# Selecting each row's last edge by three bfloat16 matmuls on split values instead of one f32 matmul, in a graph kernel on Trainium2

## What was changed

After the scan and the transpose back, ScalarE copies the value in PSUM to bfloat16 (the high part), VectorE subtracts this part from PSUM in place, ScalarE copies the rest to bfloat16 (the middle part), and VectorE subtracts again and writes the low part. The three parts add up to the f32 value. `OL` becomes bfloat16, and three bfloat16 matmuls per block accumulate in the same PSUM tile in place of one f32 matmul. They, and the row maxima behind them, come one group later. The copies and `OL` have four buffers in place of three.

```diff
--- before.py
+++ after.py
@@ -614,6 +614,7 @@
         above_mean, last_h1_ready = sem("above_mean"), sem("last_h1_ready")
         NG = 6
         BACK = (3, 4, 7)
+        DEEP = 4
         SIZES = [Q] * ((NB - 6) // Q) + [Q // 2] * ((NB - 2 - (NB - 6) // Q * Q) // 2)
         SIZES += [1] * (NB - sum(SIZES))
         GROUPS = [(sum(SIZES[:g]), w) for g, w in enumerate(SIZES)]
@@ -626,18 +627,19 @@
 
         old_lines = G[:, :, :].rearrange("p b w -> p (b w)")
         part_of = lambda at, n: old_lines[:, at * Q * P:(at + n) * Q * P]
-        assert (NG + 6) * Q * P <= RING * WX
+        assert (NG + 9) * Q * P <= RING * WX and DEEP == 4
         G1 = part_of(0, NG).rearrange("p (g q d) -> p g q d", g=NG, q=Q)
         S = part_of(NG, 3).rearrange("p (g e) -> p g e", g=3)
-        Sb = part_of(NG + 3, 3).rearrange("p (g e) -> p g e", g=3)
+        Sb = part_of(NG + 3, 6).bitcast(BF16).rearrange("p (g a e) -> p g a e", g=DEEP, a=3)
         rows_out = OQ[:, 0:T, :]
-        OL = OQ[:, T:T + 3 * Q, :].rearrange("p (g q) d -> p g q d", g=3)
+        OL = OQ[:, T:T + 2 * Q, :].rearrange("p b d -> p (b d)").bitcast(BF16).rearrange("p (g q d) -> p g q d", g=DEEP, q=Q)
         onesf = OQ[:, T + 3 * Q, :]
         pl = OQ[:, T + 3 * Q + 1, :]
         found = [sem(f"g1_in{b}") for b in range(NG)]
+        high_ready, rest_ready, middle_ready, low_ready = sem("high_ready"), sem("rest_ready"), sem("middle_ready"), sem("low_ready")
         ones_ready, miss_read, miss_done, tr_done = sem("ones_ready"), sem("miss_read"), sem("miss_done"), sem("tr_done")
-        scan_done, back_done, sb_ready, ol_ready, pool_done, pool_used, out_ready, stored = (
-            sem("scan_done"), sem("back_done"), sem("sb_ready"), sem("ol_ready"), sem("pool_done"), sem("pool_used"),
+        scan_done, back_done, ol_ready, pool_done, pool_used, out_ready, stored = (
+            sem("scan_done"), sem("back_done"), sem("ol_ready"), sem("pool_done"), sem("pool_used"),
             sem("out_ready"), sem("stored"))
 
         def line_of(g, q):
@@ -1033,11 +1035,14 @@
             h1_out(NBT - 1)
 
             for g, (n0, w) in enumerate(GROUPS):
+                back = ps[:, BACK[g % 3], 0:w * P]
 
                 act.wait_ge(back_done, g + 1)
-                if g >= 3:
-                    act.wait_ge(pool_done, ends_to(sum(GROUPS[g - 3]) - 1))
-                nc.scalar.copy(Sb[:, g % 3, 0:w * P], ps[:, BACK[g % 3], 0:w * P]).then_inc(sb_ready, 1)
+                if g >= DEEP:
+                    act.wait_ge(pool_done, ends_to(sum(GROUPS[g - DEEP]) - 1))
+                nc.scalar.copy(Sb[:, g % DEEP, 0, 0:w * P], back).then_inc(high_ready, 1)
+                act.wait_ge(rest_ready, g + 1)
+                nc.scalar.copy(Sb[:, g % DEEP, 1, 0:w * P], back).then_inc(middle_ready, 1)
 
         @block.tensor
         def _(pe):
@@ -1263,7 +1268,7 @@
             pe.wait_ge(keep_copied, 2)
             pe.wait_ge(words_summed, T)
             pe.wait_ge(sel_read, NBT)
-            for s in range(len(GROUPS) + 2):
+            for s in range(len(GROUPS) + 3):
                 if s < len(GROUPS):
                     g, (n0, w) = s, GROUPS[s]
 
@@ -1281,13 +1286,14 @@
                     g, (n0, w) = s - 1, GROUPS[s - 1]
                     pe.wait_ge(scan_done, g + 1)
                     if g >= 3:
-                        pe.wait_ge(sb_ready, g - 2)
+                        pe.wait_ge(low_ready, g - 2)
                     for q in range(w):
                         last = nc.tensor.transpose(ps[:, BACK[g % 3], q * P:(q + 1) * P], S[:, g % 3, q * P:(q + 1) * P], ident[:, :])
                     last.then_inc(back_done, 1)
-                if 0 <= s - 2 < len(GROUPS):
-                    g, (n0, w) = s - 2, GROUPS[s - 2]
-                    pe.wait_ge(sb_ready, g + 1)
+                if 0 <= s - 3 < len(GROUPS):
+                    g, (n0, w) = s - 3, GROUPS[s - 3]
+                    pe.wait_ge(middle_ready, g + 1)
+                    pe.wait_ge(low_ready, g + 1)
                     pe.wait_ge(ol_ready, g + 1)
                     for q in range(w):
                         m = n0 + q
@@ -1295,8 +1301,9 @@
 
                         if m in FIRSTB and i >= 2:
                             pe.wait_ge(pool_used, i - 1)
-                        last = nc.tensor.matmul(ps[:, 5 + i % 2, 0:P], OL[:, g % 3, q, :], Sb[:, g % 3, q * P:(q + 1) * P],
-                                                start=(m in FIRSTB), stop=(m in LASTB))
+                        for a in range(3):
+                            last = nc.tensor.matmul(ps[:, 5 + i % 2, 0:P], OL[:, g % DEEP, q, :], Sb[:, g % DEEP, a, q * P:(q + 1) * P],
+                                                    start=(m in FIRSTB and a == 0), stop=(m in LASTB and a == 2))
                         if m in ENDS:
                             last.then_inc(pool_done, 1)
 
@@ -1805,14 +1812,26 @@
                     V.tensor_tensor_scan(S[:, g % 3, 0:w * P], flags[:, n0 * P:(n0 + w) * P], ps[:, g % 3, 0:w * P], start, ALU.mult, ALU.max
                                          ).then_inc(scan_done, 1)
 
-                    if g >= 3:
-                        dve.wait_ge(pool_done, ends_to(sum(GROUPS[g - 3]) - 1))
+                if 0 <= s - 2 < len(GROUPS):
+                    g, (n0, w) = s - 2, GROUPS[s - 2]
+                    dve.wait_ge(middle_ready, g + 1)
+                    V.tensor_tensor(Sb[:, g % DEEP, 2, 0:w * P], ps[:, BACK[g % 3], 0:w * P], Sb[:, g % DEEP, 1, 0:w * P], ALU.subtract
+                                    ).then_inc(low_ready, 1)
+                if s < len(GROUPS):
+                    g, (n0, w) = s, GROUPS[s]
+                    if g >= DEEP:
+                        dve.wait_ge(pool_done, ends_to(sum(GROUPS[g - DEEP]) - 1))
                     for q in range(w):
-                        last = V.tensor_scalar(OL[:, g % 3, q, :], iota[:, 0:P], meta[:, n0 + q, 2:3], last_q[:, n0 + q:n0 + q + 1],
+                        last = V.tensor_scalar(OL[:, g % DEEP, q, :], iota[:, 0:P], meta[:, n0 + q, 2:3], last_q[:, n0 + q:n0 + q + 1],
                                                ALU.is_equal, ALU.mult)
                     last.then_inc(ol_ready, 1)
-                if s >= 2:
-                    n0, w = GROUPS[s - 2]
+                if 0 <= s - 1 < len(GROUPS):
+                    g, (n0, w) = s - 1, GROUPS[s - 1]
+                    back = ps[:, BACK[g % 3], 0:w * P]
+                    dve.wait_ge(high_ready, g + 1)
+                    V.tensor_tensor(back, back, Sb[:, g % DEEP, 0, 0:w * P], ALU.subtract).then_inc(rest_ready, 1)
+                if s >= 3:
+                    n0, w = GROUPS[s - 3]
                     for m in range(n0, n0 + w):
                         if m in LASTB:
                             row_maxima(m)
```

## The computation

```python
def reference(x, adj, L0_gnn_W, L0_gnn_a):
    h = jnp.maximum(_layernorm(x, axis=-1), 0.0)
    x = x + _L0_gnn_ref(h, adj, L0_gnn_W, L0_gnn_a)   # attention over the neighbours
    h = jnp.maximum(_layernorm(x, axis=-1), 0.0)
    x = x + _L1_gnn_ref(h, adj)
    return x

def _L1_gnn_ref(x, adj):
    ...
    def step(carry, a):                                # 128 rows of adj
        mask = a != 0
        masked = jnp.where(mask[:, :, None], x[None, :, :], neg)
        m = jnp.max(masked, axis=1)
        has_nbr = jnp.any(mask, axis=1)
        out = jnp.where(has_nbr[:, None], m, jnp.zeros((), x.dtype))
        return (carry, out)
```

## The kernel as it stood

| what | value |
|---|---|
| time, median of 3 runs | 460.96 us (460.59 to 462.55) |
| span of the profiled execution | 462.2 us |
| the profiled execution's own time | 463.98 us |
| GpSimd busy | 318.7 us, 69% |
| VectorE busy | 306.2 us, 66% |
| TensorE matmul busy | 297.2 us, 64% |
| ScalarE busy | 139.3 us, 30% |
| first scan of stage two starts | 294.88 us |
| last scan of stage two starts | 453.93 us |

### One profiled run, no edit

How to read it: one execution, slowest core, us unless ns; L and a number is a source line. 1 busy time by engine, 2 the same in 40 slices (tenths; PEclk the granted TensorE clock), 3 DMA queues, 4 the chain that set the end, 5 groups by cost and what they waited for, 6 DMA issues and landing times.

```text
span 462.2 us, 6534 instructions
## 1 busy us (share of the span) xinstructions
PE 297.2 (64%) x1984; PEld 220.2 (48%) x1984; DVE 306.2 (66%) x1197; ACT 139.3 (30%) x328; POOL 318.7 (69%) x348
## 2 busy tenths in 40 slices
PE   0949558558797959787594566365665555654463
PEld 0844224246554516446273456365554555554463
DVE  7995857799886839486877635874454455455464
ACT  1554221233456244264637424111111111111111
POOL 7980764631777777777857678777777777777770
PEclk9997876968996967898675666676778867788888
DMA  7996999992899999999416642222222222222221
GB/s 264 413 411 261 401 381 406 407 363 86 322 399 399 400 406 390 391 391 396 124 31 247 234 138 68 69 52 51 67 59 57 63 65 68 74 70 69 78 76 37
DMA packets 29313, 100.37 MB, mean 217 GB/s; under 512 B 6876, under 2 KB 14300, under 8 KB 21084
## 3 DMA queue, kind: packets, MB, share of 16 engines
q1 hardware_dynamic: 17004, 76.65, 42.0%
q0 software_dynamic: 8960, 18.94, 14.9%
q10 hardware_dynamic: 3312, 4.33, 2.6%
HBM read 93.44 MB, written 6.98 MB: 217 GB/s over the span
## 4 chain that ended last, share of the span: by engine, by line
POOL 44%; issue 16%; DVE 13%; DMA 12%; PE 8%; ACT 4%; SPq 2%; POOLq 0%; ACTq 0%; DVEq 0%
POOL G L856 24%; POOL G L829 14%; DMA adjf<-in_adj_dram 6%; POOL adjf L836 4%; DMA G<-wh_table,idx 3%; PE psf L1058 3%; PE psf L1215 2%; DMA xsf<-in_x_dram 2%; DVE G L1647 2%; ACT near L917 2%; DVE wd L1381 1%; ACT h1b L984 1%; DVE X L1424 1%; SPq L722 1%; POOL rstd L805 1%
## 5 line engine op out<-in xcount | busy, mean ns | idle before, releaser
L829 POOL DMA_INDIRECT G<-wh_table,idx x140 | 143.2, 1023 | 86.1 <-issue 39.6
L856 POOL DMA_INDIRECT G<-h_table,idx x120 | 113.5, 946 | 36.6 <-issue 36.6
L1805 DVE TENSOR_TENSOR_SCAN G<-adjf,G,psf 128x512 f32<-128x512 bf16 (+2 forms) x37 | 44.1, 1191 | 71.0 <-PE psf L1274 65.2
L1058 PE MATMUL psf<-adjf,packw 128*128 128x512 f16 x256 | 76.4, 445 | 17.8 <-DMA adjf<-in_adj_dram 11.1
L1274 PE MATMUL psf<-identf,G 128*128 128x128 f32 x120 | 24.8, 335 | 64.0 <-DMA G<-h_table,idx 64.0
L1040 ACT COPY G<-psf 128x512 f32<-128x512 f32 (+2 forms) x38 | 21.0, 552 | 139.1 <-PE psf L1286 139.1
L1215 PE MATMUL psf<-G,OQ 128*128 128x132 f32 x280 | 49.7, 334 | 11.2 <-issue 6.5
L1298 PE MATMUL psf<-G,OQ 128*128 128x128 f32 x280 | 51.9, 345 | 0.1
L1058 PEld LDWEIGHTS psf<-adjf,packw 128*128 128x128 f16 x256 | 25.6, 108 | 55.3 <-issue 19.9
L1215 PEld LDWEIGHTS psf<-G,OQ 128*128 128x128 f32 x280 | 43.9, 236 | 13.7 <-issue 11.4
L1298 PEld LDWEIGHTS psf<-G,OQ 128*128 128x128 f32 x280 | 49.0, 261 | 0.4 <-ACT G L1040 0.3
(11 more groups left out here) (192 smaller groups left out, 514.9 us busy)
## 6 DMA issues: line engine op xcount, KB each, us to landing
adjf<-in_adj_dram SPq DMA_DIRECT2D x64, 1024.0 KB, 11.6
adjf<-keep_table SPq DMA_DIRECT2D x3, 960.0 KB, 8.0
G<-wh_table,idx POOLq DMA_INDIRECT x140
out_dram<-OQ SPq DMA_DIRECT2D x32, 64.0 KB, 1.9
G<-h_table,idx POOLq DMA_INDIRECT x120, 2.6
wh_table<-OQ ACTq DMA_DIRECT2D x5, 272.0 KB, 9.1
adjf<-keep_table SPq DMA_DIRECT2D x1, 832.0 KB, 12.4
xsf<-in_x_dram SPq DMA_DIRECT2D x3, 256.0 KB, 6.9
```

The source lines that it names most:

```text
L829: pool.indirect_dma_start(G[:, plan.at[k] + b, :], None, wh_table, bass.IndirectOffsetOnAxis(ap=idx[:, n:n + 1], axis=0)).then_inc(gathere ...
L856: pool.indirect_dma_start(line_of(g, q), None, h1_table, bass.IndirectOffsetOnAxis(ap=idx[:, n0 + q:n0 + q + 1], axis=0)).then_inc(line_in ...
L1058: nc.tensor.matmul(o, packw[:, k, :], bits, start=(k == 0), stop=False)
L1805: V.tensor_tensor_scan(S[:, g % 3, 0:w * P], flags[:, n0 * P:(n0 + w) * P], ps[:, g % 3, 0:w * P], start, ALU.mult, ALU.max).then_inc(scan ...
```

## On the chip

New time over old: 1.0074, so slower.

| | before | after |
|---|---|---|
| time, median of 39 runs | 461.25 us | 464.85 us |
| ratio, 95% interval | | 1.0074 (1.0056 to 1.0093) |
| span of the profiled execution | 462.2 us | 462.7 us |
| last gather of stage two starts | 450.93 us | 447.69 us |
| last row maximum ends | 455.97 us | 456.33 us |

The change makes the kernel slower by 0.74%, that is 3.4 us of 461.25 (2.6 to 4.3). Executions fall into a faster and a slower state: the medians hold all 39 (they differ by 3.60 us), the ratio goes by the fast ones alone, and the profiled execution before (463.98 us) was a slow one. The spans of the two profiled executions differ by only 0.5 us, since what lies ahead of stage two's last 122 gathers took 3.0 us less in the one after: the first of the 122 started at 296.6 us, against 299.6.

A forecast was written before the change was run, and what follows sets the result against it. It took GpSimd's gathers, 1.25 us a block, to bound the kernel, with the cost only at the end: 6.2 us of subtractions less 1.4 and 3.0, plus unabsorbed 0.83 and about 0.5, some 3.1 us, giving 464.1 us, range 462.2 to 467.0.

The forecast's parts named there:

- VectorE's queue at the end: From the last scan of four blocks to the last row maximum: VectorE nearly full, added work lengthens it, some 3.1 us.
- the saving on the selection matrix: Selection matrix in bfloat16 on VectorE: an estimated 0.12 us off each, 12 cheaper selections giving back 1.4 us at the end.
- The rival that it named: At the end: subtractions short or overlapped, selections save more, only hand-overs remain, 1.0 us, 462.0 us; chance of same 0.27.
- The steady part is worth nothing either way: Steady part: gathers take 5.0 us per group of four, VectorE needs about 3.9, so the change costs and saves nothing.
- 3.9 us of VectorE work per group: Steady part, per group of four: subtractions, cheaper selections and the scan's 1.28 us need about 3.9 of 5.0 us.
- The prediction's reason, that the subtractions read one operand from PSUM: Steady part: because the subtractions read one operand from PSUM, GpSimd's gathers should keep their pace.
- ScalarE's second copy and the bfloat16 matmuls fitted too: Steady part: ScalarE's second copy and twelve bfloat16 matmuls for eight f32 passes fit under the gathers.
- The price of a subtraction, 691 ns for 512 elements: VectorE's two subtractions per group of four: 691 ns each, 1.4 us; at the end 0.17 us a block, 6.2 us.
- The sum: Last four-block scan to last row maximum: 6.2 us added, 1.4 given back, up to 3.0 absorbed; with hand-overs some 3.1 us.
- Its hand-over term: Last group goes from ScalarE to VectorE twice: 0.83 us idle before the last maximum not absorbed, about 0.5 us added.

## Looking back

### Why the prediction was right, and which of its terms missed

It forecast 464.1 us, 3.1 us over the kernel before, by VectorE's queue at the end; the kernel took 464.85 us, and by the ratio of 1.0074 (1.0056 to 1.0093) it is 3.4 us over. The mechanism held. That the size came so close is in part luck: the saving on the selection matrix was 1.0 us smaller than forecast, and two smaller errors the other way made up for most of it. The rival that it named, by which only the hand-overs cost, 1.0 us in all, falls: the measured difference is 2.6 us at least, and cutting the last subtractions to two columns took 2.2 us or more off the end.

**The main cause.** VectorE gets two more subtractions per group, and in the last groups, which hold one or two blocks, it has no room for them: from the scan of the last four-block group to the last scan it works 11.8 us without idle time (9.6 us apart before, with idle time), while the eight blocks between are gathered in 10.0 us. Call the tail the time from the start of the last gather to the end of the last row maximum. VectorE falls behind the gathers, so that the last scan starts 5.07 us after the last gather's start and not 3.00, and the path behind that scan grows from 2.04 to 3.57 us. With the subtractions of the last seven or eight groups cut to two columns, and nothing else changed, the tail fell from 8.64 us (9.06 in a second trace) to 6.40 us and the kernel's time to 1.0009 of the one before (0.9981 to 1.0037). With only the high part used in the last seven groups, so that their subtractions, the extra trips between ScalarE and VectorE and two of three matmuls per block are gone, it was 5.29 us, the 5.04 us of before but for 0.25 us. So of the 3.6 us between the two traces 2.2 us are the width of the subtractions (2.7 of 4.0 us by the second trace) and 1.1 us what the two-column kernel kept: the trips, a fixed part of each subtraction, and the matmuls, which no run takes apart. TensorE's granted clock does not explain it: its mean in the tail was 1.00 before and 0.92 after, but 0.70 in the kernel whose tail was 5.29 us.

**"The steady part is worth nothing either way": right.** GpSimd's gathers set the pace at 1.25 us a block, and VectorE's two subtractions went into its idle time: before its scans it idled 22.7 us in 80, where it had 42.5 us, and one gather took 944 ns where it had taken 946. With the subtractions cut to two columns in the steady part, VectorE had 61.8 us of work in 120 in place of 86.8 us, and the last 122 gathers took 151.1 us as in the kernel after, with a tail of 8.48 us. The prediction expected 3.9 us of VectorE work per group; it was 3.6 us. The prediction's reason, that the subtractions read one operand from PSUM, is not shown to be what spared the gathers: the selections, which read and write SBUF, left them alone as well. ScalarE's second copy and the bfloat16 matmuls fitted too, as the prediction said: the selection's matmuls took 20.4 us in 80 where they had taken 23.6.

**The price of a subtraction, 691 ns for 512 elements: right, but not in proportion.** One took 691 ns and the other, which writes bfloat16, 666 ns. The prediction scaled this to 0.17 us a block, and a subtraction over one block took 0.29 us; over 36 blocks the durations add up to 7.0 us. But consecutive operations of VectorE overlap a little in the trace, and the time that they occupied was 5.9 us, against 6.2 forecast. The Trainium skill (VectorE: DVE Perf Modes, section "The TRN2 errata — SBUF-src ops pay a fixed extra latency per instruction") gives (N + 151)/0.96 ns for an f32 `tensor_tensor`, 691 ns for N = 512; the trace agrees for the in-place subtraction (691 ns), though this one reads and writes PSUM.

**The cheaper selection matrix: wrong.** The prediction took off 0.12 us for each of the last twelve 128-column operations, 1.4 us in all, because a 768-column operation with 16-bit operands took 357 ns. The rows show 340 ns in place of 346, and 15.8 us busy for 64 in place of 17.6, so 0.03 us each; the last twelve occupied 2.67 us in place of 3.10, so 0.4 us. A duration of 357 ns for 768 columns doesn't say that 128 of them save anything, as a fixed part may be most of both numbers; no run changed a selection's width. The same section of the Trainium skill says that VectorE pays a fixed cost for every instruction that reads SBUF; the trace agrees in that six times the columns cost 357 ns against 340.

**The sum.** From the last scan of four blocks to the last row maximum the time grew from 11.68 us (444.29 to 455.97) to 15.38 us (440.95 to 456.33), by 3.70 us. VectorE's occupied time in it grew from 8.70 to 14.43 us, by 5.7 us, where the prediction had 6.2 less 1.4: 5.9 us of subtractions, 0.4 us less for the selections, and 0.3 us for one more row maximum, as these come one group later (8 in place of 7), which the prediction left out. The idle time fell from 2.98 to 0.95 us, where the prediction left 1.33 us of it (0.83, and 0.5 for the added hand-over). The miss of 1.0 us on the selection matrix is larger than the miss in the total of 0.6 us: the row maximum added 0.3 us to it, and the subtractions (0.3 us less than forecast) and the idle time (0.4 us less) made good 0.7 us.

**Its hand-over term, 0.5 us over the 0.83 us of idle time: roughly right, not isolated.** Behind the last scan the kernel with two-column subtractions at the end took 2.73 us and the one with only the high part there 1.99 us, 0.7 us less; over the whole tail the two differ by 1.1 us. VectorE's idle time at the two hand-overs was 0.33 and 0.62 us, 0.95 us in place of 1.33.

### What to carry to other kernels

Work added to an engine that is idle half the time was free here only where the engine waited for something slower. At the end of the pipeline, in groups of one and two blocks, the work per block was larger and the idle time soon used up, and from then on each added operation of the in-order engine counted in full: count that idle time in the stretch from the last full group to the end, not in the steady part, and leave out the part that lies behind the last hand-over. And price a small operation from a row of its own size: a subtraction over 128 columns took 0.29 us and not a quarter of 0.69, and the selection over 128 columns nearly as long as one over 768.

### What the runs showed of the hardware

VectorE's selection operation read and wrote SBUF in both kernels while GpSimd issued gathers (12 of its 15.7 us from 340 to 420 us fall into a gather in the kernel after), and no gather shows it: over 120 gathers after, the durations were 940 ns at least, 944 in the middle and 976 at most.

```profile
L858 POOL DMA_INDIRECT G<-h_table,idx x120: 940/944/976, 299.1 to 447.7; - x120
```

The Trainium skill (SBUF — State Buffer, section "Who interferes with whom") says that a `tensor_scalar` can take the port pair that VectorE shares with GpSimd and block GpSimd for the whole instruction. In this trace, where four such operations of 340 ns came with every four gathers, none of that is to be seen in the gathers' durations; whether these operations took the pair, no run shows.

In the kernel whose last subtractions cover two columns, each of these still took 0.13 to 0.21 us, against 0.67 to 0.69 us for 512 columns, so by estimate some 0.15 us of a subtraction don't depend on its width:

```profile
447.97 0.13 DVE L1819 TENSOR_TENSOR G<-psf,G 128x2 bf16<-128x2 f32 x1
...
448.92 0.21 DVE L1834 TENSOR_TENSOR psf<-psf,G 128x2 f32<-128x2 f32 x1
```
